# A two-layer graph network on one core: last-stage gathers and scatters in runs of four groups, one more early batch of x[dst], a third keep buffer

**Profiler page.** One profiled execution on the slowest core, in us unless ns is written; L12 is line 12 of the kernel. 1 busy time (PEld: TensorE's weight loads), 2 busy tenths in 40 slices (PEclk: granted clock), 3 DMA queues, 4 the chain that ended last, 5 costly groups with the idle time before them and its releaser, 6 DMA issues.

```text
span 2527.2 us, 36666 instructions
## 1 busy us (share of the span) xinstructions
PE 1990.0 (79%) x8910; PEld 1516.7 (60%) x8910; DVE 1666.9 (66%) x7418; ACT 1286.8 (51%) x3671; POOL 1900.4 (75%) x1969
## 2 busy tenths in 40 slices
PE   3999104999999938874899958979888888888886
PEld 1222103777777726754778846767766766676675
DVE  5999314777777725533566647867777777777774
ACT  0000333677777724432445537767666666666662
POOL 7777776777777777777777777777777777777775
PEclk9999555555555555555555558999999999999998
DMA  6422994555444445899977765443434344444320
GB/s 136 127 54 56 361 390 116 146 151 149 140 140 140 142 122 93 136 138 98 109 130 136 116 125 109 107 104 94 116 82 115 82 115 86 112 97 108 79 35 15
DMA packets 234288, 310.23 MB, mean 123 GB/s; under 512 B 118646, under 2 KB 161821, under 8 KB 234076
## 3 DMA queue, kind: packets, MB, share of 16 engines
q1 hardware_dynamic: 134144, 194.46, 23.4%
q0 software_dynamic: 62720, 61.82, 23.1%
q10 hardware_dynamic: 37212, 51.61, 6.0%
HBM read 194.23 MB, written 116.23 MB: 123 GB/s over the span
## 4 chain that ended last, share of the span: by engine, by line
POOL 38%; PE 18%; issue 14%; DMA 12%; DVE 10%; ACT 4%; SPq 2%; ACTq 1%; POOLq 1%; DVEq 0%
POOL out_dram L542 13%; POOL Y L538 13%; PE ps L627 12%; POOL XS L538 10%; DMA kp<-masks_d 6%; DVE hot_hi L1021 5%; PE ps L710 3%; DVE hot_lo L1020 2%; POOL xdrow L538 2%; ACT h L865 2%; DMA XS<-xaug_d,src_i 1%; DMA xl<-in_x_dram 1%; PE ps L712 1%; ACTq L843 1%; ACT xa L826 1%
## 5 line engine op out<-in xcount | busy, mean ns | idle before, releaser
L542 POOL DMA_INDIRECT out_dram<-xdrow,sidx_i x392 | 387.5, 989 | 127.3 <-issue 117.0
L538 POOL DMA_INDIRECT Y<-hop,slots_i x392 | 382.6, 976 | 119.4 <-issue 118.8
L538 POOL DMA_INDIRECT XS<-xaug_d,src_i x392 | 374.3, 955 | 125.8 <-issue 122.1
L538 POOL DMA_INDIRECT XS<-hop,slots_i x392 | 374.9, 956 | 123.5 <-issue 115.7
L538 POOL DMA_INDIRECT xdrow<-in_x_dram,dst_i x360 | 348.2, 967 | 109.7 <-issue 109.1
L627 PE MATMUL ps<-w,S 65*128 65x64 f32 x1568 | 383.0, 426 | 48.7 <-DVE S L1195 48.7
L627 PEld LDWEIGHTS ps<-w,S 65*128 65x128 f32 x1568 | 385.0, 330 | 50.8 <-DVE S L1195 50.7
L1195 DVE TENSOR_TENSOR_SCAN S<-kp,S,ps 64x512 f32<-64x512 bf16 x194 | 244.7, 1261 | 218.3 <-PE ps L712 129.0
L865 ACT ACTIVATE h<-XD,shift,rstd 128x64 f32<-128x64 f32 x784 | 278.7, 428 | 0.0
L627 PE MATMUL ps<-f_xn,r 128*128 128x192 f32 x784 | 259.1, 412 | 4.0 <-DVE t L1297 3.3
L627 PE MATMUL ps<-w_pair,dT 128*128 128x128 f32 x784 | 239.5, 461 | 0.0
(11 more groups left out here) (227 smaller groups left out, 4067.6 us busy)
## 6 DMA issues: line engine op xcount, KB each, us to landing
xaug_d<-xa ACTq DMA_DIRECT2D x48, 520.0 KB, 11.3
XD<-in_x_dram SPq DMA_DIRECT2D x48, 512.0 KB, 5.3
hop<-zb SPq DMA_DIRECT2D x48, 512.0 KB, 3.5
out_dram<-XD SPq DMA_DIRECT2D x48, 512.0 KB, 5.6
masks<-masks_d SPq DMA_DIRECT2D x24, 1024.0 KB, 6.6
xl<-in_x_dram ACTq DMA_DIRECT2D x36, 512.0 KB, 10.1
xsrc_d<-XS SPq DMA_DIRECT2D x24, 520.0 KB, 5.0
XSb<-xsrc_d SPq DMA_DIRECT2D x24, 520.0 KB
```

The costliest lines, as they stand in the source:

```text
L538: pool.indirect_dma_start(dest, None, table, bass.IndirectOffsetOnAxis(ap=index.bitcast(U32), axis=0)).then_inc(done, 16)
L542: pool.indirect_dma_start(table, bass.IndirectOffsetOnAxis(ap=index.bitcast(U32), axis=0), source, None, bounds_check=N - 1, oob_is_err=Fa ...
```

**Starting point.**

| what | value |
|---|---|
| time, median of 3 runs | 2528.85 us (2524.47 to 2533.13) |
| profiled execution | 2529.16 us, span 2527.2 us |
| PE busy | 1990.0 us (79%) |
| DVE busy | 1666.9 us (66%) |
| ACT busy | 1286.8 us (51%) |
| POOL (GpSimd) busy | 1900.4 us (75%), 1969 instructions |
| chain that ended last, by engine | POOL 38%, PE 18%, issue 14%, DMA 12%, DVE 10% |
| of it, by line | POOL out_dram L542 13%, POOL Y L538 13%, DMA kp<-masks_d 6% |

**Reference program.**

```python
# x: 100000 x 64 f32; src, dst: 50000 (dst sorted); edge_attr: 50000 x 64
def gcn(x, src, dst, W, b):                       # L0 does this twice, a relu between
    return segment_sum((x @ W)[src], dst, 100000) + b

h = relu(layernorm(x))
x = x + gcn(relu(gcn(h, src, dst, W1, b1)), src, dst, W2, b2)
h = relu(layernorm(x))
# L1: aggregation over the edges of each node
e = edge_attr @ W_e + b_e
m = concat([h[dst], h[src], e]) @ W_pre + b_pre
mean, mn, mx, std = segment mean, min, max and standard deviation of m by dst
agg = concat([mean, mn, mx, std])
out = concat([h, agg, agg * (log_deg / avg_log), agg * (avg_log / log_deg)])
return x + (out @ W_post + b_post) @ W_lin + b_lin
```

**Patch.** GpSimd gathers x[dst] for 20 batches in the first stage instead of 19, and for none in the last stage. In the last stage it gathers for four groups, then scatters the results of four groups, twelve groups behind. The keep values get a third buffer, so that each is loaded three batches ahead. The result rows now lie in all three buffers of x[dst] (12 slots, before 8 in two of them), and the last stage waits on semaphores of the earlier stages, counted further, instead of its own.

```diff
-EARLY = EB - 6
-BETWEEN = (EB - 6, EB - 5, EB - 1)
-AFTER = (EB - 4, EB - 3)
-STARTING = EB - 2
-TURN = (*range(EARLY), *BETWEEN, *AFTER, STARTING)
-XS_N, XD_N, XB_N, Y_N, X2_N, R2_N, O_N = 3, 4, 3, 12, 7, 6, 8
-SCATTER = 9
+EARLY = EB - 5
+BETWEEN = (EB - 5, EB - 4, EB - 1)
+AFTER = (EB - 3, EB - 2)
+TURN = (*range(EARLY), *BETWEEN, *AFTER)
+XS_N, XD_N, XB_N, X2_N, R2_N = 3, 4, 3, 7, 6
+KP_N = 3
+Y_N = XS_N * BATCH
+O_N = 3 * BATCH
+SCATTER = 12
+RUN = 4
...
+def all_ends(k):
+
+    return sum(groups_in(n) * TILES for n in TURN[k::3])
+
+
+def all_sources(n):
+
+    return TILES * sum(groups_in(bq % EB) > n % BATCH for bq in range(n // BATCH, 2 * EB, XS_N))
...
-        kp = [a1(f"kp{n}", [D, ROWS], BF16) for n in range(2)]
+        kp = [a1(f"kp{n}", [D, ROWS], BF16) for n in range(KP_N)]
...
-        o_rows = [xdrow[1 + n // 4][:, TILES * (n % 4):TILES * (n % 4) + TILES, :] for n in range(O_N)]
+        o_rows = [xdrow[n // BATCH][:, TILES * (n % BATCH):TILES * (n % BATCH) + TILES, :] for n in range(O_N)]
...
+        results_scattered = xd_gathered
...
+        hop2_gathered = [t for n in range(XS_N) for t in xs_gathered[n]]
...
             def load_keep(bq):
                 m = groups_in(bq % EB) * GROUP
-                if bq >= 2:
-                    hold(scanned, last_step(bq - 2) + 1)
+                if bq >= KP_N:
+                    hold(scanned, last_step(bq - KP_N) + 1)
...
                     if I == last_step(bq) + 4:
                         save_hop(bq)
-                        if bq + 2 < 2 * EB:
-                            load_keep(bq + 2)
+                        if bq + KP_N < 2 * EB:
+                            load_keep(bq + KP_N)
...
             for b in range(2, EB):
-                if b == 3:
-                    save_ends(STARTING)
...
-            for g in range(G + SCATTER):
-                if g < G:
-                    own(g)
-                if g == SCATTER:
-                    ends(STARTING)
+            for g0 in range(0, G + SCATTER, RUN):
+                for g in range(g0, g0 + RUN):
+                    if g < G:
+                        own(g)
+                if g0 == SCATTER:
                     for n in range(XD_N):
                         pool.wait_ge(out_stored1[n], 16 * len(range(n, NB, XD_N)))
-                if g >= SCATTER:
-                    results(g - SCATTER)
+                for g in range(g0 - SCATTER, g0 - SCATTER + RUN):
+                    if 0 <= g < G:
+                        results(g)
...
-                dve.wait_ge(hop2_gathered[i % Y_N], 64 * (i // Y_N + 1))
+                dve.wait_ge(hop2_gathered[i % Y_N], 16 * all_sources(i % Y_N) + 64 * (i // Y_N + 1))
...
             def final(j):
                 dve.wait_ge(final_done, j + 1)
                 need(dve, out_ready, j)
-                dve.wait_ge(xd_stored[1], 16 * len(range(1, EB, 3)))
-                dve.wait_ge(xd_stored[2], 16 * len(range(2, EB, 3)))
...
-                need(dve, out_stored3[j % O_N], 64 * (j // O_N))
+
+                k, turn = j // BATCH % 3, j // BATCH // 3
+                if turn:
+                    dve.wait_ge(results_scattered[k], 16 * all_ends(k) + 64 * BATCH * turn)
+                else:
+                    dve.wait_ge(xd_stored[k], 16 * len(range(k, EB, 3)))
                 V.tensor_tensor(o_rows[j % O_N], t0[:, :, :], t2[:, :, :], ALU.add).then_inc(out_ready, 1)
```

More of the change, by code:

```diff
@@ L261, in gnn @@
         xa_loaded, xl_loaded, xa_stored = sem("xa_loaded"), sems("xl_loaded", NXL), sems("xa_stored", NXA)
-        xd_gathered, xd_stored = sems("xd_gathered", 3), sems("xd_stored", 3)
+        xd_gathered, xd_stored = sems("xd_gathered_results_scattered", 3), sems("xd_stored", 3)
+        results_scattered = xd_gathered
         s_dv, s_pe, s_ac = sem("setup_vector"), sem("setup_products"), sem("setup_scalar")
@@ L267, in gnn @@
         s_done0 = sem("first_stage_done")
-        xs_gathered = [sems(f"xs_gathered{n}", BATCH) for n in range(XS_N)]
+        xs_gathered = [sems(f"xs_gathered_own{n}", BATCH) for n in range(XS_N)]
+        hop2_gathered = [t for n in range(XS_N) for t in xs_gathered[n]]
         xs_stored, xd_loaded, out_stored1 = sems("xs_stored", XS_N), sems("node_rows_loaded", XD_N), sems(
             "node_rows_stored", XD_N)
-        kp_loaded, hop_stored = sems("keep_loaded", 2), sems("hop_stored", 2)
+        kp_loaded, hop_stored = sems("keep_loaded", KP_N), sems("hop_stored", 2)
         biased, halves_ready, moments_ready, std_ready, inverted, recips, h_ready = (sem(t) for t in (
@@ L280, in gnn @@
             "masks_loaded", 2)
-        hop2_gathered, out_stored3 = sems("hop2_gathered", Y_N), sems("out_stored", O_N)
         summed, halves_ready3, moments_ready3, std_ready3, inverted3, recips3, h_ready3 = (sem(t + "_3") for t in (
@@ L403, in load_keep @@
                 m = groups_in(bq % EB) * GROUP
-                if bq >= 2:
-                    hold(scanned, last_step(bq - 2) + 1)
+                if bq >= KP_N:
+                    hold(scanned, last_step(bq - KP_N) + 1)
                 at = (bq % EB) * ROWS
-                sp.dma_start(kp[bq % 2][:, 0:m], masks_d[0:1, at:at + m].to_broadcast([D, m])).then_inc(
-                    kp_loaded[bq % 2], 16)
+                sp.dma_start(kp[bq % KP_N][:, 0:m], masks_d[0:1, at:at + m].to_broadcast([D, m])).then_inc(
+                    kp_loaded[bq % KP_N], 16)
             def save_sources(b):
@@ L462, in load_masks3 @@
                 sp.dma_start(masks[k][:, :, 0:m], v.to_broadcast([P, 2, m])).then_inc(mk_loaded[k], 16)
-            load_keep(0)
-            load_keep(1)
+            for bq in range(KP_N):
+                load_keep(bq)
             for nb in range(XD_N):
@@ L518, in _ @@
                 load_masks3(b)
-            for n in range(O_N):
-                sp.wait_ge(out_stored3[n], 64 * len(range(n, G, O_N)))
+            for k in range(3):
+                sp.wait_ge(results_scattered[k], 16 * all_ends(k) + 64 * sum(groups_in(b) for b in range(k, EB, 3)))
         @block.gpsimd
@@ L607, in results @@
                 for k in range(TILES):
-                    scatter(out, sidx_i[:, k, g:g + 1], o_rows[g % O_N][:, k, :], out_stored3[g % O_N])
-            for g in range(G + SCATTER):
-                if g < G:
-                    own(g)
-                if g == SCATTER:
-                    ends(STARTING)
+                    scatter(out, sidx_i[:, k, g:g + 1], o_rows[g % O_N][:, k, :], results_scattered[g // BATCH % 3])
+            for g0 in range(0, G + SCATTER, RUN):
[3 more added lines that the diff above has]
+                if g0 == SCATTER:
                     for n in range(XD_N):
                         pool.wait_ge(out_stored1[n], 16 * len(range(n, NB, XD_N)))
-                if g >= SCATTER:
-                    results(g - SCATTER)
+                for g in range(g0 - SCATTER, g0 - SCATTER + RUN):
+                    if 0 <= g < G:
+                        results(g)
         @block.tensor
@@ L1190, in scan @@
                 dve.wait_ge(transposed, J + 1)
-                dve.wait_ge(kp_loaded[bq % 2], 16 * (bq // 2 + 1))
+                dve.wait_ge(kp_loaded[bq % KP_N], 16 * (bq // KP_N + 1))
                 need(dve, scanned, J)
@@ L1194, in scan @@
                 state = S[1 - J % 2][0:D, GROUP - 1:GROUP] if J % G else 0.0
-                V.tensor_tensor_scan(S[J % 2][0:D, :], kp[bq % 2][:, q * GROUP:(q + 1) * GROUP], pT[J % 2][0:D, :], state,
+                V.tensor_tensor_scan(S[J % 2][0:D, :], kp[bq % KP_N][:, q * GROUP:(q + 1) * GROUP], pT[J % 2][0:D, :], state,
                                      ALU.mult, ALU.add).then_inc(scanned, 1)
```

**Effect.** The kernel now needs 0.9% less time.

The kernel after takes 2506.86 us (median of four, 2503.61 to 2513.84), the kernel before 2526.66 us (median of four, 2522.71 to 2533.13) beside it: a ratio of 0.991, 95% interval 0.9891 to 0.9929, or 18 to 28 us. The profiled execution after took 2513.84 us, the highest of its four, so the two traces differ by only 15.4 us of span.

What follows compares the result with a forecast made beforehand. The prediction took GpSimd, issuing gathers and scatters one by one, to bound the kernel; node-table wait 5, keep buffer 4, runs 9 and end waits 8 sum to 26 us off 2529: 2503 us, 8 times in 10 within 2492 to 2519.

Steps and rivals of the forecast that it cites:

- GpSimd sets the pace in every stage: From about 300 us on: GpSimd bounds every stage, some 1,960 gathers and scatters at 0.94 to 1.00 us plus 0.30.
- Waiting at the end for the last rows, 8 us: End of the last stage: twelve groups behind, the last scatters find rows ready; about 8 of 10.3 us vanish.
- Sixteen gathers of x[dst] moved to the first stage, net nothing but 5 us of hidden wait: From last stage to before 392 us: 20 us, net nothing; about 5 us idle before first source gather vanish.
- The third keep buffer, 4 us: DVE scan's keep loads: most waiting hidden, but GpSimd regains only some 4 of the 7.5 us lost to PE.
- the argument against the 6%: Scan waits for keep loads, 6% of the chain: GpSimd ran at full pace beside them, so little comes back.
- Runs of four, 8 to 9 us: Last stage: switches between gather and scatter fall from about 178 to about 44, saving 8 to 9 us.
- The strongest way to the other side: Last stage: gather bursts idle PE, its clock falls from 0.96 towards 0.50, PE sets pace: about 2,600 us; slower 0.07.

**Why the prediction was right, and where its terms were not.**

The forecast was 2503 us within 2492 to 2519, faster by 26 us; measured 2506.86 us, faster by 19.8 us by medians. Point by point:

- **GpSimd sets the pace in every stage: right, with PE close beside it in the second layer.** It issues some 1,960 indirect DMAs one behind another, each 0.94 to 1.00 us and 0.30 us of issue. In the kernel after it is busy 228.64 us with 235 of them between 1700 and 2000 us, with their issue 299 of 300 us. PE, at 275.78 us, has room there. In the second layer it has little: from 1300 to 1450 us in the kernel before PE was busy 150.00 of 150 us at a granted clock of 0.50, the lower of its two levels, and GpSimd had waited 4.17 us for it just ahead of that. The Trainium skill says in "Perfetto Trace Analysis", section "DMA Instruction — SWDGE (GPSIMD)", that the profiled end of such an instruction is the end of descriptor generation, not of the data movement. The trace agrees: in the kernel before, the slot gathers of the second layer took 956 ns each and those of the last stage 976 ns, though the first landed after a median of 8.7 us (1050 to 1300 us) and the second after 3.1 us (1700 to 2000 us).

- **Waiting at the end for the last rows, 8 us: right, and the distance is half or more of the gain that the order of the last stage brings.** With scatters nine groups behind, GpSimd spent 10.3 us ahead of eight scatters whose rows DVE had not yet added up, 7.9 us of it beyond the usual issue; with twelve groups behind, nothing beyond it. With all else as in the kernel after, one group by turns took a ratio of 0.996 at twelve behind and 1.0025 at nine behind: 0.65%, about 16 us, is the distance. That is twice the 8 us (11 to 22 by the two intervals), because the distance also does a second thing, next point.

- **Sixteen gathers of x[dst] moved to the first stage, net nothing but 5 us of hidden wait: half of it missed.** They do hide the wait for the node table, 5.44 us in the profiled run before and 9.49 us in a run with the batch just ahead of the last stage. The prediction put the table's landing near 389.5 us; but GpSimd was free only at 392.0 us and still had to wait, the queue of these stores still moved data behind 393 us, and DVE, which waits for the same stores, started at 396.88 us, so the last of them landed just ahead of that. What was missed is what the gathers did in their old place: they filled the time in which the last stage's pipeline has no result yet. Moved alone, with scatters nine behind, they leave GpSimd idle 11.49 us ahead of the first scatter, and the kernel took 2534.96 against 2532.7 us, a ratio of 1.0009 (0.9996 to 1.0022): no gain at all. Only the longer distance fills that time again: three more groups of gathers stand ahead of the first scatter with one group by turns, six more in the kernel after, and there it was issued with the usual 0.30 us ahead of it.

- **A new wait that was not in the sum.** The gathers of the last stage read what the second layer stores. In the kernel after GpSimd was through with its x[dst] gathers, and ready for the first gather of the last stage, at 1494.1 us; it issued it at 1499.3 us, and ACT had written the last hop rows only at 1495.96 us. That gave back about 5 us in the profiled run after, and 4 us with two keep buffers. The profiles without this gap have GpSimd waiting for PE inside the second layer instead (4.17 us in the kernel before, 4.59 us with one group by turns at twelve behind, 3.95 us with the batch moved alone). Beyond the issue the two kinds of wait come to 4.1 us before, 5.3 us after and 2.4 to 4.3 us in the others: GpSimd loses a few us to the second layer in every one, in the middle or at its end.

- **The third keep buffer, 4 us: it was nothing measurable.** The chain that ended last put 6% of the span on keep loads, some 150 us; the prediction took that for no loss and counted 4 us of a wait of GpSimd for PE. With two keep buffers, and all else as after, the ratio is 0.9912 (0.9898 to 0.9927) against 0.991. The scan's 100.7 us of waiting for keep loads and the 65.9 + 46.1 us for hop stores and node rows that stand in its place cost the same, because GpSimd kept its pace beside both. So the argument against the 6% held. The 4 us did go from where the prediction took them (the one wait of 4.17 us for PE is gone after), but it is gone with two keep buffers too, and it came back as the gap of the point above.

- **Runs of four, 8 to 9 us: right in size, wrong in its halves.** The whole came from the gathers, 981 ns each by turns and 955 ns in runs, 9.9 us over 392. For the scatters a saving was forecast too; their mean was 993 and 994 ns. Stray long operations make the difference: by turns at twelve behind 36 gathers and 21 scatters took over 1.05 us, in runs 9 gathers and 28 scatters. By ratios, 0.996 against 0.991, the runs are worth about 12 us, with a wide interval; by the last stage in the two traces, 9.2 us.

- **The strongest way to the other side did not come.** The granted clock from 1700 to 2400 us was 0.94 after, 0.96 before. Bursts of sixteen gathers cost PE a little of it (from 2300 to 2400 us 0.90 after and, with one group by turns in their place, 0.97), but it stayed far from the 0.50 of the second layer, and GpSimd, with 299 of 300 us filled, did not wait for PE.

The main cause of the gain is thus the order of the last stage, twelve behind and in runs of four: undone as a whole (one group by turns, nine behind, all else as after) the kernel took a ratio of 1.0025 where it takes 0.991 with it, 1.15% or some 29 us. The rest of the change cost about 6 us (1.0025 against 1) as long as the old order stood. Where all of that went is not shown: the profile of that kernel is of the fastest of its eleven runs and as long as the one before, with 8.24 us of idle time ahead of the first scatter in place of the 5.44 us ahead of the first source gather.

The two profiled executions, before and after, add up. Beyond the usual issue GpSimd idled 18.3 us before and 5.3 us after, 13 us less: 7.9 us at the end, 6.3 us around the first source gather, 1.2 us the other way in the second layer. The slot gathers of the last stage took 8.1 us less, scatters and source gathers 4.6 us more. That makes some 16 us, and the spans differ by 15.4 us.

The forecast sum of 26 us came near partly by luck, because its errors went both ways: the distance was worth more than its 8 us and the runs at least their 9, while the moved batch alone brought none of its 5, the keep buffer none of its 4, and the new wait took back 4 to 5.

**What to carry to other kernels.**

Where one engine issues at a fixed rate without a gap, list its gaps one by one and ask of each filler that you move what it had been covering; the same sixteen gathers were worth nothing when moved alone, and safe to move once the distance between gather and scatter had grown. A consumer that runs behind a pipeline wants a distance that covers both the fill at the start and the drain at the end. A wait with a large share of the chain on an engine that is not the one that sets the pace can be removed without effect (here 100.7 us of it): compare it with the idle time of the engine that does, before buying buffers for it.

**What the runs showed of the hardware that was not expected.**

- Indirect DMAs of one kind in a row are cheaper than by turns, and only the gathers show it in their mean: 955 against 981 ns (scatters 994 against 993 ns). Behind a switch the first two take 0.99 to 1.02 and 0.97 to 0.99 us, the later ones 0.95 (gathers) and 0.97 us (scatters). In runs fewer gathers but more scatters are strays of over 1.05 us (9 and 28, by turns 36 and 21); why is not known.
- The same gathers load the DMA engines very differently by stage, with nothing on GpSimd to see. In the kernel before, the software queue took 14.6% of the engines' time for 6.61 MB between 550 and 800 us (gathers from the node table), and 63.0% for 6.45 MB between 1050 and 1300 us (gathers from hop1 by slot). Loads on the other queue then took long to land: the keep loads a median of 14.5 us, where they took 4.5 us. How closely the gathers follow one another counts too: the last stage's, by the same slots, took 50.3% for 1.23 MB where no scatter stood between them (1483 to 1530 us), while by turns with scatters, from 1700 to 2000 us, the queue took 16.7% for 6.88 MB of both. Most slots may point at the one default row, which would be a cause; it was not tried.

Part 3 of four windows of the kernel before: 550 to 800 us, 1050 to 1300 us, 1483 to 1530 us and 1700 to 2000 us (queue, packets, MB, share of 16 engines):

```profile
q0 software_dynamic: 6358, 6.61, 14.6%
...
q0 software_dynamic: 6295, 6.45, 63.0%
...
q0 software_dynamic: 1200, 1.23, 50.3%
...
q0 software_dynamic: 7500, 6.88, 16.7%
```
